# q's bias added by TensorE, q and k normalised by VectorE out of PSUM

## What was changed

TensorE adds q's bias as one more bfloat16 matmul in the group that makes q and k: a matrix of ones times a tile that holds the bias in three parts on rows 0, 32 and 64. Setup splits the bias into these parts. q and k then stay in PSUM, in two banks by turns; ScalarE squares them there, and VectorE multiplies them by the factors from there, where GpSimd did it from SBUF. The sums of squares go to SBUF instead of PSUM. ScalarE, not VectorE, makes the middle part of the three other biases and two of their three rows. The folding of `b_norm3` uses a one-column matrix in place of one widened to 128 columns. Some setup results lie in other PSUM banks, with waits to match. The places of nearly all stages are new.

```diff
 # tensor(pe), attention
         def qkv(t):
             pe.wait_ge(x1_lo_made, t.n + 1)
-            reuse(pe, norms_weighted, t, 1)
+            reuse(pe, qk_hat_made, t, 2)
             after(pe, m.w_qkv_made, NC_ * (t.n == 0))
+            after(pe, m.rows_q_made, 3 * (t.n == 0))
+            after(pe, m.consts_made, CONSTS * (t.n == 0))
             for i, (xs, ws) in enumerate(SPLITS):
                 for c in range(NC_):
-                    last = pe.matmul(ps_qk[:, :], x1_split[a][:, xs, c, :], m.w_qkv[:, ws, c, 0:2 * C],
+                    last = pe.matmul(ps_pair[a], x1_split[a][:, xs, c, :], m.w_qkv[:, ws, c, 0:2 * C],
                                      start=(i == 0 and c == 0), stop=(i == 2 and c == NC_ - 1))
+                    if i == 0 and c == 0:
+                        pe.matmul(ps_pair[a][:, 0:C], m.ones[:], m.rows_q[:], start=False, stop=False)
...
-    ps_norms = ps_qk[:, 0:2 * H]
+    ps_pair = (ps_qk, ps_o[:, 1])
 # scalar(act), attention
         def square(t):
-            act.wait_ge(qk_biased, t.n + 1)
+            act.wait_ge(qk_done, t.n + 1)
-            act.activation(squares[:], qk[a][:], ACT.Square).then_inc(squared, 1)
+            act.activation(squares[:], ps_pair[a], ACT.Square).then_inc(squared, 1)
 # gpsimd(pool), attention
-        def normalise(t):
-            pool.wait_ge(factors_made, t.n + 1)
-            reuse(pool, qk_turned, t, 2)
-            pool.tensor_tensor(strided(qk_hat[a][:]).rearrange("p x e g -> p x g e"), head_of(qk[a][:]), over_heads(factors[a][:]), ALU.mult
-                               ).then_inc(qk_hat_made, 1)
 # vector(dve), attention
-        def biases(t):
-            dve.wait_ge(qk_done, t.n + 1)
-            dve.tensor_tensor(qk[a][:], ps_qk[:, :], m.b_qk[:], ALU.add).then_inc(qk_biased, 1)
+        def normalise(t):
+            dve.wait_ge(factors_made, t.n + 1)
+            reuse(dve, qk_turned, t, 2)
+            dve.tensor_tensor(strided(qk_hat[a][:]).rearrange("p x e g -> p x g e"), head_of(ps_pair[a]),
+                              over_heads(factors[a][:]), ALU.mult).then_inc(qk_hat_made, 1)
 # setup: vector(dve)
+        def split_q_bias(t):
+            dve.wait_ge(products, Q_BIASES)
+            dve.tensor_copy(q_high[:], ps_q_bias).then_inc(q_split, 1)
+            dve.wait_ge(q_split, 1)
+            dve.tensor_tensor(q_rest[:], ps_q_bias, q_high[:], ALU.subtract).then_inc(q_split, 1)
+
         def place_q_bias(t):
-            dve.tensor_copy(m.b_qk[:, 0:C], ps_q_bias).then_inc(m.qk_bias_made, 1)
+            dve.wait_ge(q_split, 3)
+            dve.tensor_tensor(m.rows_q[64:65, :], q_rest[64:65], q_mid[64:65], ALU.subtract).then_inc(m.rows_q_made, 1)
         def place_bias_rows(t):
-            dve.tensor_copy(bias_mid[:], bias_rest[:]).then_inc(m.biases_split, 1)
-            dve.tensor_copy(m.bias_rows[0:1, :], bias_high[0:1]).then_inc(m.rows_made, 1)
-            dve.tensor_copy(m.bias_rows[32:33, :], bias_mid[32:33]).then_inc(m.rows_made, 1)
             dve.tensor_tensor(m.bias_rows[64:65, :], bias_rest[64:65], bias_mid[64:65], ALU.subtract).then_inc(m.rows_made, 1)
 # setup: scalar(act)
+        def q_bias_rows(t):
+            act.wait_ge(q_split, 2)
+            act.activation(q_mid[:], q_rest[:], ACT.Copy).then_inc(q_split, 1)
+            act.activation(m.rows_q[0:1, :], q_high[0:1], ACT.Copy).then_inc(m.rows_q_made, 1)
+            act.activation(m.rows_q[32:33, :], q_rest[32:33], ACT.Copy).then_inc(m.rows_q_made, 1)
+
+        def bias_rows(t):
+            act.wait_ge(m.biases_split, 4)
+            act.activation(bias_mid[:], bias_rest[:], ACT.Copy).then_inc(m.biases_split, 1)
+            act.activation(m.bias_rows[0:1, :], bias_high[0:1], ACT.Copy).then_inc(m.rows_made, 1)
+            act.activation(m.bias_rows[32:33, :], bias_rest[32:33], ACT.Copy).then_inc(m.rows_made, 1)
 # setup: tensor(pe)
         def carry_norm3(t):
-            for to, cols in ((ps_gamma[:, 0:2 * C], slice(0, 2 * C)), (ps_emb[:, 0:C], slice(2 * C, 3 * C))):
+            for to, cols in ((ps_norm3_qk, slice(0, 2 * C)), (ps_norm3_v, slice(2 * C, 3 * C))):
                 for c in range(NC_):
-                    last = pe.matmul(to, b_norm3_wide[:, c], qvk3_full[:, c, cols], start=(c == 0), stop=(c == NC_ - 1))
+                    last = pe.matmul(to, m.b_norm3[:, c:c + 1], qvk3_full[:, c, cols], start=(c == 0), stop=(c == NC_ - 1))
 # tensor(pe): one more wait each
         def scores(t):
             after(pe, m.modulation2_made, t.n == 0)
+            after(pe, m.modulation3_made, t.n == 0)
 # places, some of them: sync(sp), attention, then feed-forward
-            (load_gain, (8, 10, 11, 14, 19, 25, 27, 29)),
-            (place_v, (1, 4, 9, 13, 17, 20, 23, 28)),
-            (stack_qk, (5, 6, 15, 16, 18, 21, 22, 24)),
+            (load_gain, (1, 10, 16, 17, 22, 26, 27, 28)),
+            (place_v, (5, 6, 11, 12, 13, 20, 23, 25)),
+            (stack_qk, (0, 7, 8, 14, 15, 18, 19, 21)),
-            (load_gain, (12, 26, 30, 31)),
+            (load_gain, (24, 29, 30, 31)),
 # vector(dve), attention
-            (biases, (20, 31, 37, 44, 52, 58, 63, 69)),
-            (reduce_norms, (25, 35, 40, 48, 55, 60, 65, 74)),
-            (qk_lo, (38, 42, 56, 61, 66, 72, 76, 82)),
+            (normalise, (33, 37, 44, 51, 58, 63, 70, 74)),
+            (reduce_norms, (25, 34, 41, 48, 55, 60, 66, 71)),
+            (qk_lo, (39, 42, 50, 56, 64, 68, 76, 80)),
```

More of the change, by code:

```diff
@@ L81, in __init__ @@
         self.qk_lo_made = qk_lo_made
-        self.norms_weighted = norms_weighted
+        self.qk_hat_made = qk_hat_made
         self.exp_made = exp_made
@@ L264, in setup_layer @@
     b_v_wide = sb_early("b_v_wide", [P, NC_, P])
+    q_high = sb_early("q_high", [P, C], BF16)
+    q_mid = sb_early("q_mid", [P, C], BF16)
+    q_rest = sb_early("q_rest", [P, C])
     bias_rest = sb_early("bias_rest", [P, 3 * C])
@@ L272, in setup_layer @@
     first_rows = sb_early("first_rows", [P, 3 * C])
-    b_norm3_wide = sb_early("b_norm3_wide", [P, NC_, P])
     rows_sb = sb_early("rows", [1, _ROWS[-1]])
     ones_row = sb_early("ones_row", [1, P])
-    ps_mod = m.ps_s[:, 1].rearrange("p h q -> p (h q)")
-    ps_gamma, ps_emb = m.ps_o[:, 0], m.ps_o[:, 1]
-    ps_biases, ps_fc2_b, ps_q_bias = m.ps_qkt, m.ps_o[:, 1, C:2 * C], m.ps_s[:, 0].rearrange("p h q -> p (h q)")[:, 0:C]
+    ps_first, ps_second = (m.ps_s[:, s].rearrange("p h q -> p (h q)") for s in range(SEQ))
+    ps_gamma = m.ps_o[:, 0]
+    ps_mod = ps_second
+    ps_emb = ps_first
+    ps_norm3_qk, ps_norm3_v = ps_gamma[0:1], ps_gamma[32:33, 0:C]
+    ps_biases, ps_fc2_b, ps_q_bias = m.ps_qkt, ps_first[:, C:2 * C], ps_first[:, 0:C]
     cond_here = sem("cond_here")
@@ L306, in setup_layer @@
     gammas_made = sem("gammas_made")
+    q_split = sem("q_split")
     def load(eng, to, source, signal):
@@ L349, in sync @@
         return [
-            (load_first, (0,)),
+            (load_first, (2,)),
             (load_linear, (3,)),
-            (store_gammas, (2,)),
-            (load_fc2, (7,)),
+            (store_gammas, (4,)),
+            (load_fc2, (9,)),
         ]
@@ L389, in scalar @@
             (begin, (0,)),
-            (heads, (1,)),
+            (heads, (5,)),
+            (q_bias_rows, (1,)),
             (qkv_high, (2,)),
[L392 to L395, removed]
+            (bias_rows, (18,)),
+            (high(m.w_proj, proj_full[:], proj_here), (8,)),
+            (high(m.w_fc1, fc1_full, fc1_here), (10,)),
+            (high(m.w_fc2, fc2_full, fc2_here), (55,)),
+            (qvk3_high, (82,)),
         ]
@@ L452, in gpsimd @@
             (head_mask, (2,)),
[L453 to L463, removed]
+            (proj_low, (9,)),
+            (fc_low(m.w_fc1, FC1_HIGH, 0), (16,)),
+            (fc_low(m.w_fc1, FC1_HIGH, 1), (21,)),
+            (fc_low(m.w_fc1, FC1_HIGH, 2), (22,)),
+            (fc_low(m.w_fc1, FC1_HIGH, 3), (25,)),
+            (fc_low(m.w_fc2, FC2_HIGH, 0), (32,)),
+            (fc_low(m.w_fc2, FC2_HIGH, 1), (33,)),
+            (fc_low(m.w_fc2, FC2_HIGH, 2), (36,)),
+            (fc_low(m.w_fc2, FC2_HIGH, 3), (44,)),
+            (qvk3_low(0), (50,)),
+            (qvk3_low(1), (53,)),
         ]
@@ L499, in biases @@
             pe.wait_ge(proj_here, 16)
+            pe.wait_ge(q_split, 2)
             spread(ps_biases[:, C:2 * C], OUT_B)
@@ L508, in embedding @@
             pe.wait_ge(emb_here, 16)
+            pe.wait_ge(m.biases_split, 4)
             for k in range(2 * NC_):
@@ L532, in tensor @@
             (modulation(2 * NC_, 2, ada2_here), (10,)),
-            (embedding, (14,)),
+            (embedding, (15,)),
             (carry_norm3, (19,)),
@@ L653, in vector @@
         return [
[L654 to L659, removed]
-            (split_biases, (19,)),
[L661 to L669, removed]
+            (clear_k, (1,)),
+            (heads, (0,)),
+            (shift_of_scores, (43,)),
+            (modulations1, (10,)),
+            (qkv_low, (14,)),
```

(178 more changed lines are left out.)

50 lines of the change are left out of this document (21 added, 29 removed).

## What the kernel has to compute

```python
ada = (silu(cond) @ ada_w.T + ada_b).reshape(B, 1, 6, C)
gamma1, gamma2, scale1, scale2, shift1, shift2 = [ada[:, :, i] for i in range(6)]
x1 = _ln(x) * (scale1 + 1.0) + shift1
qkv = x1 @ mat_qkv_w.T + concatenate([q_bias, 0, v_bias])     # 16 heads of 16
q = q / max(|q|, 1e-12) * exp(min(scale_mul, log 100))
k = k / max(|k|, 1e-12)
o = softmax(q k^T) v
x = x + (o @ proj_w.T + proj_b) * gamma1
x2 = _ln(x) * (scale2 + 1.0) + shift2
x = x + (gelu(x2 @ fc1_w.T + fc1_b) @ fc2_w.T + fc2_b) * gamma2
# second layer: q, k, v = layer_norm(x, norm_g, norm_b) @ Wq|Wk|Wv + bq|bk|bv
#   softmax of q over channels and of k over tokens; y = q (k^T v)
#   h = layer_norm(y, sn_g, sn_b) * (1 + scale) + shift;  x = x + gate * (silu(h) @ out_W + out_b)
```

## The kernel as it stood

| what | before |
|---|---|
| time, median of 3 runs | 188.89 us (188.55 to 189.03) |
| the profiled execution's own time | 189.01 us |
| its span on the slowest core (core 3) | 187.3 us |
| spans of the eight cores | 180.6 to 187.3 us |
| granted TensorE clock, core 3 (all cores) | 0.960 (0.960 to 0.991) |
| busy: TensorE, VectorE, ScalarE, GpSimd | 161.9, 144.6, 101.0, 104.6 us |
| TensorE, VectorE busy from 30 to 45 us | 12.75, 14.02 us |
| TensorE, VectorE busy from 105 to 120 us | 14.38, 12.21 us |

### One profiled run, no edit

The page is one execution under the profiler, slowest core; times in us unless marked ns, Lnnn a source line. Parts: engine busy times, 40 slices in busy tenths (PEclk is TensorE's granted clock), DMA queues, the critical chain, the costliest instruction groups (busy, mean ns, idle before and its releaser), DMA issues.

```text
span 187.3 us, 4220 instructions; the slowest of 8 cores (180.6 to 187.3 us)
## 1 busy us (share of the span) xinstructions
PE 161.9 (86%) x1426; PEld 122.5 (65%) x1426; DVE 144.6 (77%) x370; ACT 101.0 (54%) x249; POOL 104.6 (56%) x152
## 2 busy tenths in 40 slices
PE   1839999599798759996999989999999999999962
PEld 1626448455664647876788777878787786668731
DVE  6376899899987695598528987796678779999960
ACT  5351374245796654794066662867596725845210
POOL 8235359685737365683345664554536545476682
PEclk9999999889999996997599999999999999999998
DMA  5999607634897465454001000101100000001333
GB/s 100 251 327 232 221 5 158 216 74 109 245 198 143 104 128 114 109 154 56 3 0 56 3 2 0 61 1 55 32 0 0 7 24 0 3 3 37 103 90 106
DMA packets 23222, 16.53 MB, mean 88 GB/s; under 512 B 14465, under 2 KB 20129, under 8 KB 22945
## 3 DMA queue, kind: packets, MB, share of 16 engines
q1 hardware_dynamic: 20480, 13.89, 29.9%
q10 hardware_dynamic: 2722, 2.39, 4.5%
HBM read 10.93 MB, written 1.08 MB: 64 GB/s over the span
## 4 chain that ended last, share of the span: by engine, by line
PE 46%; DVE 19%; issue 11%; DMA 8%; SPq 7%; POOL 5%; ACT 2%; ACTq 1%; POOLq 0%; DVEq 0%
PE ps_qk L1403 9%; DMA x_all<-in_x 4%; DMA a_v_pairs<-a_v 3%; PE ps_qk L1387 3%; PE ps_x L1785 3%; PE ps_s L1810 3%; PE ps_qkt L1387 3%; PE ps_s L1749 3%; PE ps_v L1774 3%; PE ps_qk L1032 2%; DVE f_h_split L1468 2%; SPq L803 2%; PE ps_o L1796 2%; PE ps_v L973 2%; DVE f_h_split L1462 2%
## 5 line engine op out<-in xcount | busy, mean ns | idle before, releaser
L1403 PE MATMUL ps_qk<-w_fc,f_h_split 128*128 128x256 bf16 x192 | 22.9, 279 | 0.0
L1403 PEld LDWEIGHTS ps_qk<-w_fc,f_h_split 128*128 128x128 bf16 x192 | 19.3, 100 | 2.7
L1309 POOL TENSOR_TENSOR f_h_split<-f_h,f_h_split 128x256 bf16<-128x256 f32 x16 | 11.7, 728 | 14.7 <-DVE f_h_split L1462 14.7
L1032 PE MATMUL ps_qk<-w_qkv,a_x_split 128*128 128x512 bf16 x48 | 14.1, 438 | 1.8 <-DVE a_norms L1078 1.8
L1387 PE MATMUL ps_qk<-f_x_split,w_fc 128*128 128x256 bf16 x96 | 11.8, 273 | 0.3 <-ACT f_h L1346 0.2
L1387 PE MATMUL ps_qkt<-f_x_split,w_fc 128*128 128x256 bf16 x96 | 11.8, 273 | 0.0
L1810 PE MATMUL ps_s<-w_qvk,l_x_split 128*128 128x512 bf16 x48 | 11.7, 379 | 0.1
L843 POOL TENSOR_TENSOR a_qk_hat<-a_qk,a_factors 128x512 f32<-128x512 f32 x8 | 9.1, 1143 | 4.7 <-ACT a_factors L919 4.7
L1712 ACT ACTIVATE l_v<-ps_s 64x256 f32<-64x256 f32 x16 | 6.1, 378 | 9.3 <-PE ps_s L1810 8.4
L1701 ACT ACTIVATE l_kq<-ps_o,l_k_tops 128x64 f32<-128x64 f32 x32 | 9.6, 316 | 2.3 <-DVE l_k_tops L1919 2.3
L935 ACT ACTIVATE a_e<-ps_s,minus_shift 128x1024 f32<-128x1024 f32 x8 | 8.9, 1110 | 3.4 <-PE ps_s L1010 3.3
(11 more groups left out here) (188 smaller groups left out, 470.0 us busy)
## 6 DMA issues: line engine op xcount, KB each, us to landing
s_fc_full<-in_fc_w SPq DMA_DIRECT2D x2, 1024.0 KB, 10.0
s_w_ada<-in_ada_w SPq DMA_DIRECT2D x3, 512.0 KB, 12.7
a_k_stack<-a_qk_t SPq DMA_DIRECT2D x24, 64.0 KB, 2.2
a_q_stack<-a_qk_t SPq DMA_DIRECT2D x12, 128.0 KB, 2.3
a_v_pairs<-a_v SPq DMA_DIRECT2D x16, 68.0 KB, 3.8
a_gain<-gammas SPq DMA_DIRECT2D x8, 128.0 KB, 4.3
f_gain<-gammas SPq DMA_DIRECT2D x8, 128.0 KB, 3.2
l_gate<-in_cond ACTq DMA_DIRECT2D x16, 64.0 KB, 2.6
```

The costliest lines, as they stand in the source:

```text
L1032: last = pe.matmul(ps_qk[:, :], x1_split[a][:, xs, c, :], m.w_qkv[:, ws, c, 0:2 * C], start=(i == 0 and c == 0), stop=(i == 2 and c == NC_ ...
L1309: pool.tensor_tensor(h_split[t.slot(2)][:, LO, 2 * pair + 1], h[pair % 2][:, 1], h_split[t.slot(2)][:, HI, 2 * pair + 1], ALU.subtract).th ...
L1403: last = pe.matmul(ps_y[:, i], h_split[a][:, hs, f, i * P:(i + 1) * P], m.w_fc2[:, ws, f], start=False, stop=(f == F_CHUNKS - 1 and k == 2))
```

## Timing with the edit

Run time went down by 1.5%.

The changed kernel took 185.04 us in the median of 6 runs (184.61 to 186.6), the kernel before 188.96 us in the median of 6 (187.84 to 189.68). The ratio is 0.9849, 95% interval 0.98 to 0.9897: faster, by 3.9 us or 1.5%.

The account below looks back on a forecast made before the run. VectorE was taken to bound the first third, TensorE the part from 90 us. Terms: -3.1 + 1 VectorE, -1.7 queue, about -1 latency, +1 TensorE, some lost: about 3.3 us less, 185.6 us, between 181.5 and 189.5.

Parts of the forecast that it names:

- Three bias-row operations off VectorE: -3.1 us.: First third, attention's tiles made ready: three of four bias-row operations (1.37, 1.18, 0.56 us on the chain) go to ScalarE.
- +1 us on VectorE for q's split.: VectorE gains two 256-column operations, each about half a 0.69 us pass, and one short row: about 1 us in all.
- The normalising pass takes about the 0.69 us of the bias pass.: On VectorE, per tile, a normalising pass of about equal length replaces the 0.69 us bias pass, so work stays equal.
- Each tile's latency falls by 0.69 and 0.45 us.: Bias pass gone (0.69 us), GpSimd's 1.13 us product moved to VectorE (about 0.45 us); about -1 us not hidden.
- -1.7 us on the queue, the feed-forward gain's load being issued later.: The gain's load, 1.66 us on the chain ahead of v's placing, is issued later: -1.7 us.
- +1 us on TensorE for eight bias matmuls.: TensorE gets eight bias matmuls of 256 columns, about 0.12 us each, 1 us in all.
- Slower if the pass stalls VectorE's list behind ScalarE's factors: 191 us.: Normalising pass waits for ScalarE's logarithm and exponential, stalling VectorE half a microsecond per eight tiles; about 191 us; slower: 0.18.
- Some of it is lost later.: TensorE is nearly full from 90 us, so early gains reach the end only as its half starts sooner; about 3.3 us left.

## Review

### Why the forecast time held, and which of its steps did not

185.6 us was forecast and 185.04 us measured, but the sum came out by other terms than it was made of, so that the two lie this close is in part luck.

- **The main cause.** In the kernel before VectorE is the fullest engine from 30 to 60 us (busy 27.5 us, TensorE 25.5, in the medians of the cores), and the change relieves it in two ways, of which neither was enough without the other: GpSimd's list is emptied beside it, and three bias-row operations leave it. The changed kernel is at 0.9849 of the kernel before (0.98 to 0.9897). With the three operations put back on VectorE it is at 0.999 (0.9934 to 1.0046). With eight dead passes of the old multiplication's size back on GpSimd, which nothing waits for, it is at 1.008 (1.0045 to 1.0114). Both stand on the second PSUM bank and the new order: with q and k in one bank the changed kernel is at 1.0804, with the old places in the engines' lists at 1.0336. The trace says by what way the dead passes act: some of VectorE's SBUF instructions stretch beside GpSimd's (one from 0.23 to 1.18 us), and its same 368 instructions are busy 144.1 us instead of 138.9, in the medians of the cores. The same shows without dead passes: the fourth bias-row operation, which VectorE makes in both kernels, took 1.70 us before, beside GpSimd's multiplication, and 0.95 us after. The forecast counted GpSimd's passes only as latency. How much of the gain the stretching alone makes is open: the dead passes met other instructions than the old multiplication did, and the row that went from 0.23 to 1.18 us took 0.51 us in the kernel before.
- **"Three bias-row operations off VectorE: -3.1 us."** As a term by itself it failed. Moved alone, in the kernel before, it gave a ratio of 1.0003 (0.9953 to 1.0052), with 1.0 us of VectorE's time come back as a wait for ScalarE. Put back into the changed kernel it takes the gain away (187.84 us, 0.999), but by another sum: the three operations took 1.25 us, TensorE's wait for the low part of q and k behind them rose (0.5 to 0.9 us in the changed kernel, 1.5 to 2.1 us with them), and its granted clock fell on five cores from 30 to 45 us, to 0.68 on one, where it fell on three in the changed kernel. Their 3.26 us in the kernel before were VectorE beside a busy GpSimd.
- **"+1 us on VectorE for q's split."** The three new instructions took 0.36, 0.42 and 0.42 us, 1.2 us in all, so the size held. The sum left out that two copies of 0.41 and 0.42 us, of q's bias and of the widened matrix, fall away.
- **"The normalising pass takes about the 0.69 us of the bias pass."** Mis-sized: 1.08 us in each of eight tiles, 3.1 us more of VectorE than forecast. It reads and writes in the permuted order that GpSimd had, at 1.13 us; the 0.69 us were those of a pass over contiguous elements. That the order makes the difference is argued, not tried.
- **"Each tile's latency falls by 0.69 and 0.45 us."** The first half held: the bias pass is gone. The second is 0.05 us (1.13 - 1.08).
- **"-1.7 us on the queue, the feed-forward gain's load being issued later."** The first product with v starts at 48.6 us instead of 50.6 (median of the cores), which agrees in size; it was not tried by itself.
- **"+1 us on TensorE for eight bias matmuls."** On core 2 of the changed kernel the product behind a bias matmul starts 0.11 us after it (30.29 and 30.40 us), 0.21 us in the first tile, so about 1 us in all; the estimate held. What it did not see is the other side: TensorE's wait for the sums of squares by head, 1.8 us on core 3, is gone with the second bank, and the clock fell on three cores from 30 to 60 us and not on eight.
- **"Slower if the pass stalls VectorE's list behind ScalarE's factors: 191 us."** The mechanism is real: with the old places in the engines' lists VectorE of the changed kernel waits 5.3 us there, 3.9 us at once, and the kernel takes 193.95 us, 1.0336 of the kernel before. With the new places no core waits there for more than 0.2 us. They put two to seven other stages of VectorE between the sums and the pass, the old ones one to five, and ScalarE's places are new as well; which of the two does it was not tried.
- **"Some of it is lost later."** It held, and the loss was larger than the 0.5 us in the sum: the lead is 3.6 us at the last scores and 1.8 us at the last output product, in the medians of the cores.

The Trainium skill, "SBUF — State Buffer", section "Who interferes with whom", says that a VectorE instruction with two SBUF inputs contends with a GpSimd instruction that reads SBUF, that copies, casts and operations of a tensor with a scalar can take the shared port pair too, in modes that their operands must allow, and that the loser is blocked for the whole instruction. The traces agree: the stretched rows are of these kinds, and the passes that read PSUM did not change (0.679 and 0.686 us).

### What to carry to other kernels

A length on the chain of waits is not yet a saving: move the piece alone, and put it back alone, before it enters a sum, for here the same three operations were worth nothing in one kernel and the whole gain in the other. Price an operation that changes engines by a row with the same access pattern, not by one with the same number of elements. Work on GpSimd can be paid for on VectorE as well, even where nobody waits for it; and a changed stage needs its places in the lists made anew with it, or it can end slower than it began.

### What the runs showed of the hardware that was not expected

- The same cast of 128x768 elements took 1.36 us on VectorE in the kernel before and 0.55 us in the changed kernel with it put back; the copy of one row of 768 took 1.19 and 0.35 us. GpSimd was at work beside both in the kernel before, and idle in the other.
- A VectorE instruction over 16 elements per partition, of SBUF data, took 1.18 us in the mean beside eight dead passes on GpSimd, where it took 0.23 us without them.
- In the changed kernel with the bias-row operations put back, pauses of about 2 us stand beside a lower clock of TensorE: 0.68 over 15 us on a core with a 2.1 us wait. On three other cores with such a wait (3, 4 and 7) the clock stayed at 1.00 in that stretch, so the pause alone does not decide it.
